# Two key stacks, first scores behind the key/value projection, and a reordered drain in a fused attention kernel

### Which function is being tuned?

```python
qn = layer_norm(Q, ln_q_g, ln_q_b)
q = (qn @ Wq + bq); k = KV @ Wk + bk; v = KV @ Wv + bv      # split in 16 heads
attn = softmax(q @ k.T / sqrt(16)); ctx = attn @ v
x = Q + (ctx @ Wo + bo)
x = x + silu(layer_norm(x) @ W1 + b1) @ W2 + b2              # FF = 1024
# linear attention on the same context, then a layer norm
Q_phi = elu(x); K_phi = elu(KV)
Z = 1 / (Q_phi @ K_phi.sum(0) + 1e-6)
out = layer_norm(x + (Q_phi @ (K_phi.T @ KV)) * Z) * gamma + beta
```

### Which lines change?

`k_stack` gets two slots (room is made by placing four setup tiles in the not yet used probabilities tile); SyncE copies the keys ahead of the queries, and waits for the softmax scores of one batch earlier. TensorE computes half 0 of the first tile's scores directly behind `project_kv`, ahead of the linear attention; VectorE reduces them ahead of the linear attention's residual. ScalarE takes the first gate ahead of the x normalisation and of the key features. Where no batch is being projected (the drain), TensorE's order differs, and in the last feed-forward VectorE makes two of the four low parts that GpSimd made.

```diff
-        k_stack = sb("k_stack", [P, 2, PAIRS, LK], F32R)
+        k_stack = sb("k_stack", [P, 2, 2, PAIRS, LK], F32R)
...
                 def copy_keys():
-                    if is_first(f):
-                        sp.wait_ge(k_fixed, 9)
-                    if a is not None:
-                        sp.wait_ge(st_ps, done(a, PAIRS))
+                    if number(f) < 2:
+                        sp.wait_ge(k_fixed, 1 + 8 * done(f))
+                    if b is not None:
+                        sp.wait_ge(st_ps, done(b, PAIRS))
...
                 if f is not None:
+                    copy_keys()
                     if not is_first(f):
                         copy_queries()
-                    copy_keys()
...
# TensorE
-                if e is not None:
+                if f is None and e is not None:
+                    up(0)
                     q_phi_columns(e, a)
-                up(0, [0])
-                if f is not None:
+                    up(1, [0])
+                    linear_attention(e, b)
+                elif f is not None:
+                    if e is not None:
+                        q_phi_columns(e, a)
+                    up(0, [0])
                     project_kv(f, a, b)
-                if e is not None:
-                    linear_attention(e, b)
-                up(0, [1])
-                if f is not None:
+                    if d is not None:
+                        scores(a, b, e, 0, 0)
+                    if e is not None:
+                        linear_attention(e, b)
+                    up(0, [1])
                     k_columns(f, a, e)
-                up(1, [0])
+                    up(1, [0])
                 if a is not None:
...
-                    scores(a, b, e, 0, 0)
+                    if d is None or f is None:
+                        scores(a, b, e, 0, 0)
                     scores(a, b, e, 0, 1)
...
+                if f is None:
+                    down(1)
                 if b is not None:
                     hidden_columns(b, a)
-                down(1)
+                if f is not None:
+                    down(1)
...
# ScalarE
-                    if not is_first(f):
-                        normalise_x()
...
-                if a is not None:
-
-                    act.wait_ge(c_loaded[a.slot], 16 * (a.half + 1))
...
                 if not is_last(d):
                     gate(0)
...
+                if f is not None and not is_first(f):
+                    normalise_x()
...
                 hidden_hi(0)
+                if a is not None:
+                    act.wait_ge(c_loaded[a.slot], 16 * (a.half + 1))
...
# VectorE
                 if is_last(d):
                     hidden(d, 2)
+                    last_hidden_lo(d, 0)
+                if d is not None and f is not None:
+                    maxima(a, 0, 0)
                 if e is not None:
                     residual_out(e)
...
```

More of the change, by code:

```diff
@@ L70, in build @@
         tilt = sb("tilt", [P, 2, KD])
-        q_tilt_wide, ff_tilt_wide = sb("q_tilt_wide", [P, KD, P]), sb("ff_tilt_wide", [P, KD, P])
         q_tilt_row, ff_tilt_row = sb("q_tilt_row", [1, P]), sb("ff_tilt_row", [1, P])
-        ones = sb("ones", [P, LQ])
-        bv_wide = sb("bv_wide", [P, KD, P])
         bo_all, b2_all = sb("bo_all", [P, D]), sb("b2_all", [P, D])
@@ L128, in build @@
         wq_raw = hn
+        q_tilt_wide, ff_tilt_wide, bv_wide = (probs_all[:, 1 + i].rearrange("p (k n) -> p k n", k=KD) for i in range(3))
+        ones = probs_all[:, 4]
         cn = hn[:].rearrange("p t (n w) -> p t n w", w=SQ)
@@ L146, in build @@
             sem(n) for n in ("passed", "ones_set", "wq_ordered", "fixed_set", "ident_set"))
-        k_fixed = sem("k_fixed")
+        k_fixed, a_late = sem("k_fixed"), sem("a_late")
         bq_ps, b1_ps, rows_ps, w_hid, dense_hid, gain_set, proj_set = (
@@ L295, in copy_keys @@
                             r = 32 * part + DH * ab
-                            sp.dma_start(k_stack[r:r + DH, ab].bitcast(F32), src[64 * ab:64 * ab + 64].bitcast(F32)
+                            sp.dma_start(k_stack[r:r + DH, f.slot, ab].bitcast(F32), src[64 * ab:64 * ab + 64].bitcast(F32)
                                          ).then_inc(k_stacked, 16)
@@ L457, in scores @@
                                             q_stack[0:96, a.slot, p, t * P:(t + 1) * P],
-                                            k_stack[0:96, :, p], start=True, stop=True)
+                                            k_stack[0:96, a.slot, :, p], start=True, stop=True)
                 last.then_inc(s_ps, 1)
@@ L522, in ffn_down @@
                     pe.wait_ge(x2_set, done(e, QT))
-                if t == 0:
+                if t == 0 and is_last(d) and u >= 2:
+                    pe.wait_ge(a_late, u - 1)
+                elif t == 0:
                     pe.wait_ge(a_split, done(d, NU, u + 1))
@@ L543, in scores_T @@
                 for ab in range(2):
-                    last = nc.tensor.matmul(S[0:LK, p % 4, ab * LQ:(ab + 1) * LQ], k_stack[0:100, ab, p],
+                    last = nc.tensor.matmul(S[0:LK, p % 4, ab * LQ:(ab + 1) * LQ], k_stack[0:100, a.slot, ab, p],
                                             q_stack[0:100, a.slot, p], start=True, stop=True)
@@ L778, in period @@
                 hidden_hi(0)
+                if a is not None:
+                    act.wait_ge(c_loaded[a.slot], 16 * (a.half + 1))
+                    wait(act, kp_split, number(a))
+                    nc.scalar.activation(k_phi[:], cs[:, a.slot], ACT.Relu, scale=-1.0).then_inc(c_mined, 1)
+                    act.wait_ge(c_mined, done(a))
+                    nc.scalar.activation(k_phi[:], k_phi[:], ACT.Exp, scale=-1.0).then_inc(c_exped, 1)
                 gate(2)
@@ L941, in hidden, with last_hidden_lo @@
                                        op0=ALU.add, op1=ALU.mult).then_inc(act_set, 1)
+            def last_hidden_lo(d, u):
+                dve.wait_ge(a_hid, done(d, NU, u + 1))
+                if u == 0:
+                    dve.wait_ge(f2_ps, number(d))
+                lo_part(a_lo[:, u], act_f[:, u], a_hi[:, u]).then_inc(a_split, 1)
             def residual_out(e):
@@ L1087, in period @@
                     hidden(d, 3)
+                    last_hidden_lo(d, 1)
                 if d is not None and not is_last(d):
@@ L1090, in period @@
                 if a is not None:
-                    maxima(a, 0, 0)
+                    if d is None or f is None:
+                        maxima(a, 0, 0)
                     maxima(a, 0, 1)
@@ L1201, in _ @@
             G.memset(c_lo[:, :, D:KVW].bitcast(F32), 0.0).then_inc(fixed_set, 1)
+            pool.wait_ge(fixed_set, 3)
+            G.memset(k_stack[:].bitcast(F32), 0.0).then_inc(k_fixed, 1)
             def scale_and_shift(i, mv_sem, var_sem, rstd_sem, mean_sem, shift_sem, used, b, centre):
@@ L1247, in hidden_lo @@
                 def hidden_lo(u):
-                    if d is not None:
+                    if d is not None and not is_last(d):
                         pool.wait_ge(a_hid, done(d, NU, u + 1))
@@ L1252, in hidden_lo @@
                         G.tensor_tensor(a_lo[:, u], act_f[:, u], a_hi[:, u].bitcast(F32), ALU.subtract).then_inc(a_split, 1)
+                if is_last(d):
+                    pool.wait_ge(f2_ps, number(d))
+                    for u in (2, 3):
+                        pool.wait_ge(a_hid, done(d, NU, u + 1))
+                        G.tensor_tensor(a_lo[:, u], act_f[:, u], a_hi[:, u].bitcast(F32), ALU.subtract).then_inc(a_late, 1)
                 if b is not None:
@@ L1294, in fill_key_rows @@
                 pool.wait_ge(fixed_set, FIXED_COUNT)
[L1295 to L1300, removed]
+                pool.wait_ge(shift1, 1)
+                for slot in range(2):
+                    for n, rows_ in enumerate((4, 3, 2, 1)):
+                        pool.wait_ge(k_fixed, 1 + 8 * slot + 2 * n)
+                        for ab in range(2):
+                            G.memset(k_stack[96:96 + rows_, slot, ab].bitcast(F32), float((n + ab) % 2)).then_inc(k_fixed, 1)
+                pool.wait_ge(k_fixed, 17)
             periods(pool, period, fill_key_rows)
```

### Where does the old version spend its time?

The page is one execution under the profiler, slowest core; times in us unless marked ns, Lnnn a source line. Parts: engine busy times, 40 slices in busy tenths (PEclk is TensorE's granted clock), DMA queues, the critical chain, the costliest instruction groups (busy, mean ns, idle before and its releaser), DMA issues.

```text
span 892.8 us, 21162 instructions
## 1 busy us (share of the span) xinstructions
PE 853.7 (96%) x7230; PEld 773.0 (87%) x7230; DVE 712.1 (80%) x1638; ACT 548.9 (61%) x1228; POOL 604.5 (68%) x943
## 2 busy tenths in 40 slices
PE   6869999999999999999999999999999999999995
PEld 3458999999999899999999899989999999998885
DVE  4677888888888888888888888888888888888765
ACT  3546666666666666766667666666766666675541
POOL 5235467776766777676677767767776676776766
PEclk9989999999999999999999999999999999999997
DMA  7433355443244444334444433444443334444001
GB/s 216 68 67 57 54 83 84 83 66 65 61 63 83 84 83 66 66 65 59 80 85 83 71 68 64 61 75 84 83 73 69 63 64 68 83 84 66 3 12 36
DMA packets 57680, 63.64 MB, mean 71 GB/s; under 512 B 8035, under 2 KB 45029, under 8 KB 57574
## 3 DMA queue, kind: packets, MB, share of 16 engines
q1 hardware_dynamic: 56870, 61.51, 38.7%
q10 hardware_dynamic: 704, 0.79, 0.7%
HBM read 15.87 MB, written 8.39 MB: 27 GB/s over the span
## 4 chain that ended last, share of the span: by engine, by line
PE 52%; DVE 24%; issue 11%; ACT 9%; DMA 2%; SPq 1%; POOL 1%; DVEq 0%; ACTq 0%; POOLq 0%
PE X L528 15%; PE X L328 13%; DVE neg_max L932 10%; PE S L544 7%; PE X L560 6%; PE X L440 4%; DVE stats L908 3%; PE X L370 2%; DVE act_f L940 2%; DVE x L1111 2%; DVE xT_lo L919 2%; ACT xn L697 2%; ACT late L693 2%; DVE k_lo L1100 2%; PE S L370 2%
## 5 line engine op out<-in xcount | busy, mean ns | idle before, releaser
L1252 POOL TENSOR_TENSOR a_lo<-act_f,a_hi 128x512 fp32r<-128x512 f32 x128 | 164.0, 1292 | 46.2 <-ACT a_hi L687 45.9
L821 ACT ACTIVATE probs_all<-S 120x512 f32<-120x512 f32 x256 | 138.0, 600 | 29.7 <-PE S L544 29.5
L440 PE MATMUL X<-hT_lo,w_hi 128*128 128x256 f32 x512 | 151.1, 295 | 0.0
L528 PE MATMUL X<-w_lo,a_hi 128*128 128x256 f32 x512 | 145.2, 284 | 0.0
L932 DVE TENSOR_REDUCE neg_max<-S 128x8 f32<-128x960 f32 x128 | 141.1, 1144 | 3.6 <-PE S L456 3.6
L693 ACT ACTIVATE late<-X 128x512 f32<-128x512 f32 x128 | 75.2, 587 | 111.6 <-PE X L440 111.6
L440 PE MATMUL X<-hT_hi,w_lo 128*128 128x256 f32 x512 | 143.1, 279 | 0.0
L440 PE MATMUL X<-hT_hi,w_hi 128*128 128x256 f32 x512 | 143.0, 279 | 0.0
L528 PE MATMUL X<-w_hi,a_hi 128*128 128x256 f32 x512 | 142.5, 278 | 0.0
L528 PE MATMUL X<-w_hi,a_lo 128*128 128x256 f32 x512 | 142.5, 278 | 0.0
L940 DVE SCALAR_TENSOR_TENSOR act_f<-late,X 128x512 f32<-128x512 f32 x128 | 87.4, 683 | 42.6 <-ACT late L693 42.6
(11 more groups left out here) (165 smaller groups left out, 2405.6 us busy)
## 6 DMA issues: line engine op xcount, KB each, us to landing
q_stack<-q_hi SPq DMA_DIRECT2D x62, 256.0 KB, 5.5
xs<-in_x_dram SPq DMA_DIRECT2D x32, 256.0 KB, 2.8
q_stack<-q_lo SPq DMA_DIRECT2D x31, 256.0 KB, 7.0
out_dram<-x_tiles SPq DMA_DIRECT2D x31, 256.0 KB, 2.1
k_stack<-k_hi SPq DMA_DIRECT2D x128, 60.0 KB, 4.1
cs<-in_ctx_dram SPq DMA_DIRECT2D x32, 120.0 KB, 2.2
k_stack<-k_lo SPq DMA_DIRECT2D x64, 60.0 KB, 3.9
act_f<-in_L_xattn_W_dram SPq DMA_DIRECT2D x1, 1024.0 KB, 6.4
```

What stands on the lines that cost most here:

```text
L440: last = nc.tensor.matmul(o, (w1_hi, w1_lo)[s][:, c, m * P:(m + 1) * P], (hT_hi, hT_lo)[v][:, c], start=(n == 0), stop=(n == len(parts) - 1))
L528: last = nc.tensor.matmul(X[:, 0, t * D:(t + 1) * D], (a_hi, a_lo)[s][:, u, lo:lo + P], (w2_hi, w2_lo)[v][:, 2 * u + i], start=(u == 0 and ...
L821: nc.scalar.activation(probs[:, 2 * p:2 * p + 2], S[0:LK, p % 4].rearrange("k (h q) -> k h q", h=2), ACT.Exp).then_inc(probs_set, 1)
L1252: G.tensor_tensor(a_lo[:, u], act_f[:, u], a_hi[:, u].bitcast(F32), ALU.subtract).then_inc(a_split, 1)
```

### How long did it take before?

| what | value |
|---|---|
| time, median of 3 runs | 893.68 us (893.67 to 897.76) |
| profiled execution: own time / span in the trace | 894.62 us / 892.8 us |
| TensorE (PE) busy | 853.7 us, 96% of the span |
| VectorE / ScalarE / GpSimd busy | 712.1 / 548.9 / 604.5 us |
| PE busy between 126 and 800 us | 670.5 of 674 us |
| PE busy between 0 and 80 us | 59.0 of 80 us |
| PE busy between 820 and 893 us | 58.6 of 73 us |
| PE idle before `scores` (L456), put down to `k_stack` copies | 4.4 us, 3 times |
| median of a `q_lo` copy from issue to landing | 7.0 us |

### What was predicted before the run?

The prediction took TensorE to bound the kernel away from its ends. A new wait of 0.6 us over some 29 periods adds 17 us, less 3 us at the ends: +14 us, 907 us, 8 times in 10 between 890 and 917.

### What happened to the run time?

The kernel now needs 5.6% more time.

The kernel became slower: 945.42 us (941.01 to 952.52) against 894.62 us, ratio 1.0565 with a 95% interval of 1.0507 to 1.0622. The forecast was slower: 907 us, 8 times in 10 between 890 and 917.

A forecast was written before the change was run, and what follows sets the result against it.

The forecast's parts named there:

- That the wait closes a loop: At the first scores: TensorE waits about 0.8 us every period; the chain starts at the maxima's transposition, so slack can't recover it.
- That the order of keys and queries makes it: In SyncE's queue: six key issues now precede the query copies, so the last query copy lands at 487.5 us, scores needed 486.70.
- The size of the wait: At the first scores: about 0.8 us per period, perhaps 0.2 returned by earlier VectorE maxima; 0.6 us over 29 periods, +17 us.
- The ends' gain of 3 us: In the pipeline's filling and draining: reordered drain and second key stack remove some 3 us of TensorE's idle time.
- That little is to be won in the middle: Away from the two ends: TensorE is hardly ever idle, so moving other engines' work earlier can win little.

### Why was the prediction right in direction and wrong in cause and size?

The main cause: the first scores were moved to a place that TensorE reaches 13.5 us after the first maxima copy of SyncE's queue, and by then the nine DMA copies that they read have not all landed. In an ordinary period the ninth is in at 14.8 us; TensorE waits for it in every full period, 44.3 us in all. With the six key copies issued ahead of the maxima copies, and nothing else edited, that wait was gone and the kernel took 895.93 us instead of 945.42; with the scores' place put back instead, 889.99.

The step that failed is the one that made and priced this wait. The forecast counted the three query copies alone, blamed the turned order of keys and queries, and put the cost at 0.6 us in each of 29 periods, +17 us. The scores read the six key copies too, so no order of the nine helped, and 28 periods cost +52.6 us.

- **That the wait closes a loop: right.** It was said that the last query copy would land about 0.8 us after TensorE reaches the scores, in every period, and that the chain starts at the maxima's transposition, so that slack can't win it back. The trace shows exactly this chain: the maxima copy, the queue's issues, a landing of 7.0 us, the scores 0.09 us later, and 12.25 us of work to the next maxima copy.
- **That the order of keys and queries makes it: wrong.** The forecast named as the cause that the change turns this order round. With the order put back the kernel took 946.87 us, as long as with it; with two of the six key copies moved behind the queries 935.14. In each the last of the nine copies was in 14.3 to 15.1 us after the maxima copy. The order only decides which copy is waited for. What counts is that the place moved forward by 3 us, while the keys, ready 5 us earlier, still left behind the maxima copies.
- **The size of the wait: too small.** 0.6 us per period was forecast, 0.8 of wait less 0.2 from earlier maxima on VectorE. An ordinary period grew from about 25.9 to 27.1 us, 1.2 us: twice the forecast. The scores started 14.85 us after the maxima copy, where the linear attention had started at 13.51 us: 1.34 us instead of 0.8. Of the difference 0.24 us is a later issue of the last query copy (gaps in the queue), 0.21 a longer landing (7.01 us for 6.8) and 0.09 the start of the scores. From this place to the next maxima copy it took 12.25 us instead of 12.38, so 0.13 us came back for the 0.2; with the scores and their maxima put back this stretch was as short, so that it came from earlier maxima is not shown.
- **The long periods: not foreseen.** Seven periods took 29.2 to 31.4 us and make some 20 of the 52.6 us. In each a slow issue of key copies lengthened the wait, and the granted clock fell to 0.50 around its end; the one taken apart lost 1.28 us to later issue and 1.57 us to the clock. What decides whether the clock falls stays open: in an eighth period a wait of 2.33 us left it at 1.00. Between the third maxima copy and the 28th period after it, the average period was 27.81 us (88.38 to 867.17 us) against 25.94 before (84.10 to 810.29): +52.6 us in all.
- **The ends' gain of 3 us: wrong.** The stretch up to the third maxima copy took 4.3 us longer (88.38 against 84.10), and the one from the 28th period's end to the end of the span 1.0 us longer (83.5 against 82.5). With the scores' place put back they were still 3.1 and 1.9 us longer, so the early place isn't what cost this. In the drain the reordering moved TensorE's waits rather than removing them: the wait for `hn` that ended after 1.34 us in the kernel before is gone, and waits for `a_lo` of 0.84 and 0.47 us and for `cnT_lo` of 1.09 us have come.
- **That little is to be won in the middle: wrong by some 10 us.** With the scores' place put back, periods were 25.59 us, 0.35 less than before, though TensorE's idle time in the middle was only 3.5 us of 674. The 0.35 us is a wait that was hidden in its busy time. In the kernel before, the query projection waits for `xT_lo` from VectorE behind the maxima's transposition; the weight load shows it, while the matmul in front is modelled long enough to cover it:

```profile
472.60 0.27 PE L484 MATMUL S<-ident,neg_max 128*32 128x128 f32 x1
472.95 0.19 PEld L328 LDWEIGHTS X<-xT_lo,wq_hi 128*128 128x128 f32 x1 [0.35 <-DVE xT_lo L919]
```

  With the scores' place put back the projection follows at once:

```profile
444.94 0.27 PE L483 MATMUL S<-ident,neg_max 128*32 128x128 f32 x1
444.96 0.36 PE L327 MATMUL X<-xT_lo,wq_hi 128*128 128x256 f32 x1
```

  Over 27 full periods the step from the first of these matmuls to the next was 0.39 us on average before and 0.05 after; other steps differ by up to 0.13 us and cancel. Which part of the change made `xT_lo` ready earlier was not tried. The early place itself wins nothing: with no copy waited for it cost 6.9 us (895.93 against 889.02).

Of TensorE's clock the Trainium skill ("TensorE: Matmul & The Clock Gate", Part 1) says that it has two levels, 1.2 and 2.4 GHz, and is lowered by a lack of activity. The trace agrees on the levels: the granted clock is 1.00 or 0.50, and matmuls of 258 columns start 0.12 us and, behind the wait, 0.22 us apart. That the falls came with the waits fits the second part, but not every long wait had one.

### What carries over to other kernels?

When an operand's consumer is moved forward, list every copy that it reads, and count from the event that releases the first of them: issues in the queue, landing of the last, then the consumer's place. Where that is longer than the place allows, the sum of the loop is the period, and reordering the copies among themselves changed little but the name in the list of waits (935 to 947 us in three orders); issue some of them before the releasing event instead. And ask first what the earlier place is worth with no wait at all: here it cost 6.9 us.

### What did the runs show of the hardware that was not expected?

- SyncE's issues are uneven. A pair of key copies is usually issued in 1.23 us, but some took 1.5 to 2.7 us, in the kernel before as well (2.66 us at 199.10, in a period of 25.90 us), where no time was lost by it. Where the queue set the period, 1.1 us of slow issue made a period 1.0 us longer.
- The query copies between on-chip buffers were limited by transfer as well as by issue. The DMA view of the changed kernel, 507 to 536 us, in 40 slices of 0.725 us (busy tenths of the 16 engines, then GB/s):

```profile
DMA  0000007764332799999950006300000000000000
GB/s 11 0 0 0 18 23 174 218 230 131 107 98 85 249 133 138 130 116 121 141 65 8 6 0 246 116 0 0 0 0 0 0 0 0 23 0 0 0 0 0
```

  While the query copies run, the engines are 90% busy or more and move 116 to 141 GB/s. The Trainium skill ("DMA: Bandwidth & Descriptors", Specifications) puts the fabric's ceiling at 435 GB/s; here the measurement decides, since three copies of 256 KB take some 6 us at about 130 GB/s, and the last of them lands 7.0 us after its issue. What holds the rate so far below the ceiling no run here shows.
- Waits of TensorE of some 2 us came with a fall of the granted clock in some cases, not in all. In the changed kernel the granted clock fell to 0.50 around the end of seven waits of 1.84 to 2.73 us, and stayed at 1.00 with one of 2.33 us. With the copy order put back it fell with waits of 1.61 and 1.78 us and stayed with one of 2.02 us.
